# Row broadcasts of a tridiagonal step as transposes, the pivot dot ahead of the dots of y, and the product with p's rows ahead of the root

**Profile.** How to read it: one execution, slowest core, us unless ns; L and a number is a source line. 1 busy time by engine, 2 the same in 40 slices (tenths; PEclk the granted TensorE clock), 3 DMA queues, 4 the chain that set the end, 5 groups by cost and what they waited for, 6 DMA issues and landing times.

```text
span 764.3 us, 14224 instructions; the slowest of 8 cores (761.7 to 764.3 us)
## 1 busy us (share of the span) xinstructions
PE 393.8 (52%) x2444; PEld 314.7 (41%) x2444; DVE 693.3 (91%) x4984; ACT 246.2 (32%) x965; POOL 280.2 (37%) x1166
## 2 busy tenths in 40 slices
PE   4882047776655544333225316620000179999996
PEld 3772046665544433222113215410000058877873
DVE  6788999999999999999998999999999848888883
ACT  1220023333333343334332219920000034454552
POOL 2551035655555555555552003320000014434432
PEclk9999999999999999999999999975555569999999
DMA  4000000000000000000000003300000001122111
GB/s 87 1 2 0 0 2 1 2 2 1 3 2 0 3 1 3 2 1 3 2 1 2 13 0 91 105 1 0 0 0 0 0 1 52 53 56 75 52 53 52
DMA packets 9406, 13.88 MB, mean 18 GB/s; under 512 B 2666, under 2 KB 3298, under 8 KB 9315
## 3 DMA queue, kind: packets, MB, share of 16 engines
q1 hardware_dynamic: 9315, 12.97, 6.3%
HBM read 9.03 MB, written 3.93 MB: 17 GB/s over the span
## 4 chain that ended last, share of the span: by engine, by line
DVE 51%; issue 22%; PE 20%; ACT 3%; DMA 2%; POOL 1%; DVEq 0%; POOLq 0%; ACTq 0%; SPq 0%
PE bank L1913 9%; DVE yv L873 3%; DVE F L906 2%; DVE dm L894 2%; DMA xin<-in_x_dram 2%; DVE av L864 2%; DVE F L901 2%; DVE sgh L857 2%; PE bank L1978 2%; DVE q L911 2%; DVE nw L898 2%; DVE lf L695 2%; DVE k L920 1%; DVE rv L882 1%; DVE qg L925 1%
## 5 line engine op out<-in xcount | busy, mean ns | idle before, releaser
L1405 ACT ACTIVATE sq<-bank 119x1 f32<-119x1 f32 (+58 forms) x118 | 19.5, 166 | 269.2 <-PE bank L1780 269.2
L1788 PE MATMUL bank<-F,yv 119*119 119x2 f32 (+58 forms) x236 | 42.8, 250 | 107.0 <-DVE yv L873 106.9
L1788 PEld LDWEIGHTS bank<-F,yv 119*119 119x119 f32 (+58 forms) x236 | 32.5, 192 | 128.2 <-DVE yv L873 128.1
L1760 PE MATMUL bank<-C,F 118*118 118x118 f32 (+58 forms) x236 | 53.5, 322 | 44.7 <-DVE F L901 44.5
L1699 POOL TENSOR_TENSOR outL<-outA,outH 121x512 fp32r<-121x512 f32 x16 | 20.7, 1291 | 135.4 <-DVE outH L424 135.4
L1599 POOL TENSOR_TENSOR colp<-LQ,RPS 118x1 f32<-118x1 f32 (+58 forms) x117 | 21.8, 187 | 110.5 <-ACT RPS L1367 110.5
L1760 PEld LDWEIGHTS bank<-C,F 118*118 118x118 f32 (+58 forms) x236 | 32.2, 191 | 54.8 <-DVE F L901 54.7
L1685 POOL TENSOR_TENSOR prn<-pr,rsum 128x512 f32<-128x512 f32 x32 | 33.2, 1057 | 55.9 <-DVE rsum L1315 55.9
L1768 PE MATMUL bank<-C,F 118*118 118x118 f32 (+58 forms) x236 | 51.4, 313 | 0.0
L1878 PE MATMUL bank<-C,ev 120*120 120x120 f32 x1 | 0.5, 456 | 86.2 <-DVE bi L971 86.2
L1784 PE MATMUL bank<-F,LQ 119*119 119x1 f32 (+58 forms) x236 | 40.5, 240 | 0.0
(11 more groups left out here) (552 smaller groups left out, 1824.2 us busy)
## 6 DMA issues: line engine op xcount, KB each, us to landing
xin<-in_x_dram SPq DMA_DIRECT2D x16, 240.0 KB, 2.9
xres<-in_x_dram SPq DMA_DIRECT2D x16, 240.0 KB, 3.0
out_dram<-res SPq DMA_DIRECT2D x16, 240.0 KB, 2.7
w_sb<-in_L_gnn_W_dram SPq DMA_DIRECT2D x2, 256.0 KB
C<-consts_dram SPq DMA_DIRECT2D x1, 326.0 KB, 4.3
gwb<-in_L_gnn_g_w_dram SPq DMA_DIRECT2D x1, 60.0 KB
thb<-in_L_gnn_th_w_dram SPq DMA_DIRECT2D x1, 60.0 KB
phb<-in_L_gnn_ph_w_dram SPq DMA_DIRECT2D x1, 60.0 KB
```

Of the source, the lines that this page charges most:

```text
L1760: mm(bank[0][0:n, 0:n], spread(F[0:n, 3 * k + 4:3 * k + 5], n), ident[0:n, 0:n], start=True, stop=True).then_inc(s_row, 1)
L1788: mm(bank[4][0:m, k:k + 129:128], spread(yv[0:m, k:k + 1], m), F[0:m, 3 * k + 2:3 * k + 4], start=True, stop=True).then_inc(s_dy, 1)
```

**Timings so far.**

- time before: 766.1 us, median of 3 runs (765.95 to 766.71)
- profiled execution, slowest core: span 764.3 us
- spans of the 8 cores: 761.7 to 764.3 us
- mean granted TensorE clock by core: 0.907 to 0.920
- VectorE (DVE): 693.3 us busy, 91% of the span
- TensorE matmuls (PE): 393.8 us busy, 52%
- TensorE weight loads (PEld, overlap PE): 314.7 us, 41%
- GpSimd (POOL): 280.2 us, 37%
- ScalarE (ACT): 246.2 us, 32%
- chain that ended last, by engine: DVE 51%, issue 22%, PE 20%, ACT 3%

**Computes.**

```python
degv = A.sum(axis=0) + A.sum(axis=1) - jnp.diagonal(A)
dinv = jax.lax.stop_gradient(degv ** (-0.5))
Ln = dinv[:, None] * (jnp.diag(degv) - A) * dinv[None, :]
_, U = jnp.linalg.eigh(Ln)
agg = jnp.einsum('vn,bvd->bnd', U, features)     # features: relu(layernorm(x))
...                                              # two products, attention, batch norm: z
return jnp.einsum('nv,bvd->bnd', U, z) + z       # and x is added
```

**Patch.** Both row broadcasts (`rows` of p, `x_rows` of x) become transposes. On ScalarE the product with p's rows (`p_term`) is issued ahead of the root `sq`. On TensorE the pivot dot, which waits for the updated column, is issued ahead of the dots of y, which wait for y.

```diff
             for k in range(STEPS):
 
+                if k >= 1:
+                    p_term(k - 1)
                 act.wait_ge(s_dx, k + 1)
                 act.activation(sq[0:N - 1 - k, k:k + 1], bank[3][0:N - 1 - k, 3:4], ACT.Sqrt,
                                scale=4.0).then_inc(s_sq, 1)
                 s, half_ = divmod(k - LEAF_AT, 2)
                 turned = 0 <= s < SWEEPS and half_ == 1
-                if k >= 1:
-                    p_term(k - 1)
                 if turned:
                     leaf_sign(s)
...
-                mm(bank[0][0:n, 0:n], spread(F[0:n, 3 * k + 4:3 * k + 5], n), ident[0:n, 0:n], start=True,
-                   stop=True).then_inc(s_row, 1)
+                pe.transpose(bank[0][0:n, 0:n], spread(F[0:n, 3 * k + 4:3 * k + 5], n), ident[0:n, 0:n]).then_inc(s_row, 1)
...
-                mm(RX[k % 2][0:n, 0:n], spread(F[0:n, 3 * k + 3:3 * k + 4], n), ident[0:n, 0:n], start=True,
-                   stop=True).then_inc(s_xrow, 1)
+                pe.transpose(RX[k % 2][0:n, 0:n], spread(F[0:n, 3 * k + 3:3 * k + 4], n), ident[0:n, 0:n]).then_inc(s_xrow, 1)
...
                 pe.wait_ge(s_y, k + 1)
-                mm(bank[4][0:m, k:k + 129:128], spread(yv[0:m, k:k + 1], m), F[0:m, 3 * k + 2:3 * k + 4], start=True,
-                   stop=True).then_inc(s_dy, 1)
-
                 if k >= 1:
                     pe.wait_ge(s_col, k)
                 mm(bank[5][0:m, k:k + 1], spread(cols[0:m, k:k + 1] if k >= 1 else LQ[0:m, m - 1:m], m), ident[0:m, m - 1:m], start=True,
                    stop=True).then_inc(s_rr, 1)
+
+                pe.wait_ge(s_y, k + 1)
+                mm(bank[4][0:m, k:k + 129:128], spread(yv[0:m, k:k + 1], m), F[0:m, 3 * k + 2:3 * k + 4], start=True,
+                   stop=True).then_inc(s_dy, 1)
                 rows(k)
```

**Effect.** The edit cost 1.7% of the run time.

The changed kernel took 779.22 us (median of 4 runs, 778.89 to 779.63) against 766.26 us for the kernel before (4 runs, 765.95 to 766.71): ratio 1.0169, 95% interval 1.0154 to 1.0183. It is 13.0 us slower.

A forecast was written before the change was run, and what follows sets the result against it. It took early steps as bound by VectorE and TensorE in turn, and the 96 sweep steps by VectorE. Gains of 2.4 us (first 16), some 0.5 us (last six) and zero (sweeps) gave about 3 us: 763.0 us, between 757 and 769.

The forecast's parts named there:

- early steps: First 16 tridiagonal steps, no sweep work filling VectorE; VectorE and TensorE alternate; forecast gain 0.15 us each, 2.4 us.
- the dots of x and the root some 0.25 us sooner: Early steps: one transpose frees TensorE after 0.2 to 0.3 us, against 0.72 us for the two-pass product.
- steps with sweeps: The 96 tridiagonal steps between first 16 and last six; VectorE nearly always busy, faster TensorE shortens nothing; taken as zero.
- the size that the prediction gave to the whole change: Whole kernel: a gain of about 3 us, to 763.0 us; faster by over 0.2% given chance 0.53.
- in the other half the column is early and nothing changes: Half of the 96 steps with sweeps: updated column comes early, so the pivot dot put first costs nothing.
- pays for most: Early steps: moved product brings the column perhaps 0.25 us sooner, covering most of the pivot dot's 0.40 us hold.
- The sum for the 96 steps with sweeps: Half get dots of y up to 0.2 us later, less the earlier column's gain; half unchanged; taken as zero.
- The prediction did warn that VectorE might come to wait for the dots of y: Strongest counter-case: column no earlier in 48 sweep steps, each loses 0.15 us, 7 us in all, kernel at 770 us.

**Why the prediction was wrong.**

The main cause: the pivot dot was put ahead of the dots of y, behind a wait for y that was left standing, so that the dots of y start one dot later, and VectorE's next instruction, `nw`, waits for them (in 54 of the 118 steps by the view of VectorE's waits). With the order of the two dots put back and all else of the change kept, the kernel took 762.94 us instead of 779.22; with that order alone in the kernel before it took 784.35 us instead of 766.47. VectorE's wait for the dots of y was 0.2 us in all before the change, 18.0 us with it, and 0.2 us again with the order put back.

- The gain from the faster broadcasts is real, but was sized too high in the early steps and left out behind them. The prediction had the dots of x and the root some 0.25 us sooner in an early step. With the transposes alone the dots of x start 0.23 us after the rows of p instead of 0.51, but the root starts only 0.18 us sooner, and the first 15 steps fall from 46.8 to 44.5 us, 0.15 us a step. In the steps with sweeps, where a faster TensorE was to shorten nothing, those with a sweep's second half gain 1.3 us. That this kernel is 3.1 us faster (763.37 us), the size that the prediction gave to the whole change, is a coincidence.
- The step that failed first: "in the other half the column is early and nothing changes". It read the change as a pivot dot that waits for the column alone. The diff leaves the wait for y ahead of it. The trace of the changed kernel shows a column ready at 133.28 and a pivot dot that starts at 133.96, once y is there. Taking that one wait away brought the time to 773.29 us, so it costs 5.9 us, 2.1 us of them in this half of the steps with sweeps (133.9 to 131.8 us).
- The Trainium skill (TensorE: Matmul & The Clock Gate, Part 3, The mechanism) says that matmuls start and end strictly in program order. By that rule a wait ahead of the pivot dot holds the dots of y too, and a pivot dot held up by its column does the same; the traces agree, with the dots of y at 134.30 behind a pivot dot at 133.96 in the changed kernel, and, with the first wait for y taken out, at 134.83 behind a pivot dot at 134.49 that waited for its column.
- The step that failed second: that an earlier column "pays for most" of the 0.40 us by which a pivot dot holds the dots of y (the pitch of the two, from one start to the next). Early steps were to gain 0.15 us each. The product with p's rows, moved ahead of the root, did bring the column about as much sooner as forecast: in an early step it ends 1.99 us after the start of p's rows with the transposes alone, and 1.78 us with the product moved as well. But y came as soon as the column: in the changed kernel with only the order of the dots put back, an early step has y at 30.46 and the column at 30.45. So the pivot dot found no gap ahead of y to run in, and the dots of y came a pitch later (32.64 and 33.01 in the changed kernel). An earlier column saves only the time by which it came behind y (0.13 us with the transposes alone), not the pitch: over the first 15 steps the new order costs 0.43 us a step in the kernel before (46.8 to 53.2 us), and still 0.31 us a step with the earlier column (43.3 to 48.0 us).
- The sum for the 96 steps with sweeps was zero; they lost 4.5 us (sweep's first half) and 6.8 us (second half). Against the same kernel with the old order of the dots, the order costs 2.5 and 8.6 us there. The other 2.0 us of the first half stay when the order is put back (131.4 us against 129.4 before) and are not there with the transposes alone (129.2), so they go with the product that was moved ahead of the root. VectorE is busy nearly all the time there, but its program order puts `nw` close behind `dm`, the instruction that reads the updated column, and before the change the dots of y were ready just in time in a step with a sweep's second half: at 134.54 for an `nw` that started at 134.58. There a delay larger than that slack became a wait, busy as the engine was around it.
- The prediction did warn that VectorE might come to wait for the dots of y, but in half of the steps with sweeps only and at 7 us; the wait came in both halves and in the early steps.
- That the root now stands behind the product with p's rows is not the cause of the loss: with the order of the dots put back and this kept, the kernel is 3.5 us faster than before. Its 2.0 us in the steps with a sweep's first half are made up for by 1.2 us in the first 15 steps (44.5 to 43.3 us) and by the transposes.

**What to carry to other kernels.**

When a diff moves an instruction on an engine that runs its instructions in program order, follow the waits as well as the instructions: a wait that stays behind in its old place holds everything that was moved under it (5.9 us here). Between two ready instructions of TensorE, put first the one whose reader comes next on the busiest engine, which was worth 16.3 us here: the dots of y are read by VectorE at once, while the pivot dot is read three of the step's own instructions later. A busy share of VectorE of 91% didn't make it safe from a later operand; look at the slack between the operand's end and its first reader.

**What the runs showed of the hardware that was not expected.**

The 0.43 us that VectorE waited for the dots of y in an early step did not lengthen it by as much (0.31 us a step over the first 15, against the changed kernel with the old order of the two dots), since a part came back at once. The column of p (L901) took 0.311 us on average between 20 and 50 us in the kernel before, and 0.152 us in the changed kernel, with the same operands. In the changed timeline GpSimd's large subtraction (L1611, 33.15 to 33.56) is over before L901 starts at 33.70; in the kernel with the order put back it overlaps the column, which takes 0.313 us on average and ends with it:

```profile
31.11 0.42 POOL L1611 TENSOR_TENSOR LQ<-LQ,RXS 112x112 f32<-112x112 f32 x1
31.23 0.31 DVE L901 TENSOR_TENSOR F<-dm,rv 112x1 f32<-112x1 f32 x1
```

The Trainium skill (SBUF — State Buffer, SBUF: two separate sides) says that a VectorE operation with two SBUF inputs and a GpSimd operation that reads SBUF exclude each other for a whole instruction. These rows agree in that the VectorE operation starts second and ends right behind the other, at 31.54 us against 31.53; no run took the overlap away by itself.
